# Value weight's low parts on GpSimd, and the second batch's input modulation shared by VectorE and ScalarE

## The edit

The four low parts of the value weight move from VectorE to GpSimd: the first two ahead of the key low parts of batch 0, the third and the fourth each ahead of the next key low part. Of the four modulations of batch 1, those of feature tiles 0 and 2 move from ScalarE to VectorE, behind its last query feature of batch 0 and ahead of the output weight's transposes; ScalarE still writes their high parts, and the waits follow.

```diff
+        H_BY_DVE = (("h", 1, 0), ("h", 1, 2))
...
                     if key[0] == "h":
-                        use_split(key, act_at)
+                        use_split(key, dve_at if key in H_BY_DVE else act_at)
...
 # tensor: wait_tr
+                elif old in H_BY_DVE:
+                    pe.wait_ge(val_dve, dve_at[old] + 1)
                 else:
                     pe.wait_ge(val_act, act_at[old] + 1)
...
 # scalar: modulate
                     key = (kind, b, kt)
+                    if key in H_BY_DVE:
+                        to_hi(key)
+                        continue
                     act.wait_ge(tr_full, tr_at[key] + 1)
...
 # vector
+            def modulate(key):
+
+                dve.wait_ge(tr_full, tr_at[key] + 1)
+                wait_val(key)
+                nc.vector.tensor_scalar(val_tile(key), tr[tr_at[key] % 2][:, :], modc[:, 1, key[2], key[1]:key[1] + 1],
+                                        modc[:, 0, key[2], key[1]:key[1] + 1], ALU.mult, ALU.add).then_inc(val_dve, 1)
...
                         if t < TT - 1:
                             weight_transpose(VW, t + 1)
-                        if t >= 1:
-                            weight_to_lo(VW, t - 1)
...
-                if b == 0:
-                    weight_to_lo(VW, TT - 1)
-                else:
+                if b >= 1:
                     attention(b - 1, 0)
                 feature(("k", b, TT - 1))
...
                 feature(("q", b, TT - 1))
+                if b == 0:
+                    for key in H_BY_DVE:
+                        modulate(key)
...
 # gpsimd
             for b in range(NB):
+                if b == 0:
+                    weight_to_lo(VW, 0)
+                    weight_to_lo(VW, 1)
                 for t in range(TT):
+                    if b == 0 and t >= 2:
+                        weight_to_lo(VW, t)
                     if t >= 1:
                         to_lo(("k", b, t - 1))
```

## The program it belongs to

```python
mod = (silu(c) @ wmod).reshape(4, 6, 1, 512)
sa, ca, ga, sb, cb, gb = mod[:, 0], mod[:, 1], ...       # ga, gb: magnitude held at 0.25 or more
h = layernorm(x) * (1 + ca) + sa
# linear attention, 16 heads of 32
q, k, v = (heads(h @ w.T + bias) for each)
qp, kp = elu(q) + 1, elu(k) + 1
kv = einsum('bhsd,bhse->bhde', kp, v)
z = einsum('bhsd,bhd->bhs', qp, kp.sum(axis=2))[..., None]
attn = einsum('bhsd,bhde->bhse', qp, kv) / (z + 1e-6)
x = x + ga * (attn @ o_w.T + o_b)
h = layernorm(x) * (1 + cb) + sb
x = x + gb * (fwht(silu(h @ W1.T) * (h @ W3.T)) @ W2.T)  # fwht: Walsh-Hadamard transform over 2048
```

## Baseline

| | |
|---|---|
| measured, median of 3 | 821.93 us (821.34 to 822.23) |
| the profiled execution's own time | 822.31 us |
| its span in the trace | 820.6 us |
| mean granted TensorE clock | 0.981 |
| TensorE matmul busy | 770.8 us (94%) |
| VectorE busy | 610.3 us (74%) |
| GpSimd busy | 466.1 us (57%) |
| ScalarE busy | 353.3 us (43%) |
| loads into `wmx`, 1024 KB each | median 6.2 us from issue to landing |

### One profiled run, no edit

The page is one execution under the profiler, slowest core; times in us unless marked ns, Lnnn a source line. Parts: engine busy times, 40 slices in busy tenths (PEclk is TensorE's granted clock), DMA queues, the critical chain, the costliest instruction groups (busy, mean ns, idle before and its releaser), DMA issues. The chain is left out here.

```text
span 820.6 us, 10308 instructions
## 1 busy us (share of the span) xinstructions
PE 770.8 (94%) x3429; PEld 611.9 (75%) x3429; DVE 610.3 (74%) x885; ACT 353.3 (43%) x592; POOL 466.1 (57%) x352
## 2 busy tenths in 40 slices
PE   6898999999998699999999999978999999999996
PEld 3674786786786487778888888856788888888884
DVE  5877574784787669989879778798757767766757
ACT  3646655656556345453543524332333333233220
POOL 4437427636636848727536545778663554455476
PEclk9998999999999899999999999998999999999998
DMA  8864313513652374334335224202342242241042
GB/s 243 156 171 143 122 53 105 165 52 98 195 105 65 111 193 93 92 113 80 105 75 127 74 58 102 91 14 106 74 96 72 39 100 72 34 102 52 0 154 103
DMA packets 201319, 82.17 MB, mean 100 GB/s; under 512 B 174764, under 2 KB 176816, under 8 KB 201272
## 3 DMA queue, kind: packets, MB, share of 16 engines
q1 hardware_dynamic: 184760, 77.40, 36.0%
q10 hardware_dynamic: 16512, 4.19, 2.3%
HBM read 61.61 MB, written 19.94 MB: 99 GB/s over the span
## 5 line engine op out<-in xcount | busy, mean ns | idle before, releaser
L671 PE MATMUL bank<-bx_hi,aw_hi 128*128 128x512 f32 x452 | 176.7, 391 | 4.3 <-DVE u L1811 3.2
L673 PE MATMUL bank<-bx_hi,aw_lo 128*128 128x512 f32 x452 | 176.5, 390 | 0.0
L672 PE MATMUL bank<-bx_lo,aw_hi 128*128 128x512 f32 x452 | 176.3, 390 | 0.0
L671 PE MATMUL bank<-f_hi,hd_hi 128*128 128x512 f32 x256 | 104.0, 406 | 11.2 <-DVE g L1878 6.6
L672 PE MATMUL bank<-f_lo,hd_hi 128*128 128x512 f32 x256 | 102.4, 400 | 0.0
L671 PEld LDWEIGHTS bank<-bx_hi,aw_hi 128*128 128x128 f32 x452 | 84.9, 188 | 23.4 <-issue 5.5
L673 PE MATMUL bank<-f_hi,hd_lo 128*128 128x512 f32 x256 | 102.1, 399 | 0.0
L2023 POOL TENSOR_TENSOR aw_lo<-ftr,aw_hi 128x512 fp32r<-128x512 f32 x74 | 100.5, 1372 | 0.1
L672 PEld LDWEIGHTS bank<-bx_lo,aw_hi 128*128 128x128 f32 x452 | 85.0, 188 | 18.1
L673 PEld LDWEIGHTS bank<-bx_hi,aw_lo 128*128 128x128 f32 x452 | 84.9, 188 | 18.0
L1811 DVE TENSOR_TENSOR u<-bank,u 128x512 f32<-128x512 f32 x120 | 80.3, 682 | 19.7 <-PE bank L673 19.7
(11 more groups left out here) (210 smaller groups left out, 1663.4 us busy)
## 6 DMA issues: line engine op xcount, KB each, us to landing
fraw<-in_L_ffn_W_dram SPq DMA_DIRECT2D x448, 32.0 KB, 1.9
wmx<-in_L_wmod_dram SPq DMA_DIRECT2D x4, 1024.0 KB, 6.2
c_raw<-in_L_ffn_W_dram SPq DMA_DIRECT2D x16, 256.0 KB
xt<-_attn_hidden_states_dram SPq DMA_DIRECT2D x16, 256.0 KB, 2.8
w_hadamard_scratch<-c_out ACTq DMA_DIRECT2D x8, 512.0 KB, 4.3
x_scratch<-xt SPq DMA_DIRECT2D x16, 256.0 KB, 2.1
f2raw<-w_hadamard_scratch SPq DMA_DIRECT2D x8, 512.0 KB, 3.6
xp<-x_scratch SPq DMA_DIRECT2D x16, 256.0 KB, 2.8
```

Source lines behind the costliest of these rows:

```text
L671: nc.tensor.matmul(o, l_hi, r_hi, start=first, stop=False)
L672: nc.tensor.matmul(o, l_hi, r_lo, start=False, stop=False)
L673: return nc.tensor.matmul(o, l_lo, r_hi, start=False, stop=last)
```

## Measured

The kernel needs nearly the same time, 0.5% more.

The changed kernel takes 825.51 us, median of 8 runs (823.12 to 828.06), beside 821.61 us before (8 runs, 819.92 to 822.32). The ratio is 1.005, with a 95% interval of 1.003 to 1.0071: slower by about 4 us, and outside the range of 820.3 to 823.3. The profiled execution of the changed kernel took 828.06 us, the longest of its eight, with a span of 826.3 us; that of before had 820.6. So this pair of traces shows 5.7 us, more than the typical loss: 5.1 us of it are there by VectorE's reciprocal for batch 1 (82.89 us, before 77.76), and the last 0.6 us came behind it and are not explained.

A forecast was written before the change was run, and what follows sets the result against it. TensorE was taken to set the time almost everywhere (770.8 of 820.6 us busy). Value parts 0, at worst minus 0.7 us, and modulation 0.2 to 0.7 gained summed to about 0.3 saved: 821.6 us, 8 in 10 between 820.3 and 823.3.

The forecast's parts named there:

- The first two fit into idle time before 31.5 us: Value weight's low parts on GpSimd: the first two are made in its idle time before 31.5 us.
- The fourth lands where it did, or 0.6 us later: Value weight's last low part on GpSimd: done at 37.2 us, VectorE's was at 37.06; 0.6 later if feature operations intervene.
- the worst case: Value low parts on GpSimd: the place gives 0, at worst a loss of 0.7 us, if VectorE's features get between.
- Splitting the modulation is worth 0.2 to 0.7 us: Batch 1 modulation shared by VectorE and ScalarE: next transposes 0.7 to 0.8 us earlier, part perhaps waited away; gain 0.2 to 0.7.
- The feared collision: Load into the output weight transposes' buffer starts 3.3 us later, misses batch two's modulation products; with fourth part slipping, about 824.0 us.
- At most 4.3 us is on offer: TensorE's waits at both places: 1.6 us for value low parts, 2.7 us for ScalarE to empty transpose banks.

## Review

### Why the prediction was wrong

The forecast was 821.6 us; the kernel took 825.51.

**The main cause.** The value weight's last low part came about 3 us later than before (40.02 us against 37.05, where the whole trace was 0.5 us later), because GpSimd made it behind two key low parts in a queue that started late. TensorE waited 3.8 us for these parts instead of 1.6 and then ran at half clock, so that fifteen matmuls took 6.38 us instead of 3.53. Those two terms, 2.2 and 2.85 us, make 5.05 of the 5.11 us that the traces show lost between VectorE's first key bias of batch 0 and its first query feature. The same stretch is the value stage in what follows. With the value low parts on GpSimd alone the kernel took 1.0052 of the time before (1.0033 to 1.0072), as slow as with the whole change (1.005). With all four of them ahead of the key low parts and the rest of the change kept, it took 0.9986 (0.9972 to 1.0). The place behind the key parts is what hurts.

**"The first two fit into idle time before 31.5 us": this step failed.** The trace of before showed GpSimd idle for 7.48 us ahead of its first key low part, released by ScalarE, and the forecast took that for free time. In the program, a wait for the loads of the value and the output bias stands ahead of the batch loop; before, it ended earlier than the key part's own wait and left no mark in the profile. The bias landed at 31.19 us in the changed kernel, and the first two value parts were done at 34.19. With that wait alone moved to the output bias's first use they were done at 31.23, and the ratio fell from 1.005 (1.003 to 1.0071) to 1.0019 (1.0005 to 1.0032). The wait could have been found in the program, and its end in the trace of before: the output bias was issued at 24.0 us and took 5.4 us to land, near 29.4, too late for two parts by 31.5. In the changed kernel it was issued at 24.9 and took 6.3 us, which makes the 31.2.

**"The fourth lands where it did, or 0.6 us later": right for the queue, wrong for its start.** The forecast added four GpSimd operations, 5.7 us, to a start at 31.52 and came to 37.2 us. The first of the four started at 34.16, they took 5.86 us, and the end was 40.02. With the bias wait out of the way it was 38.60, in a run that was 0.69 us behind the kernel before at its first key bias (26.02 against 25.33). The rest, 0.7 us, is the worst case that had been named. GpSimd's operations took 1.7 to 1.84 us rather than 1.28 where VectorE's key features ran beside them, and two features took 2.96 us on VectorE instead of about 0.7 each. The Trainium skill says in "SBUF — State Buffer", section "Who interferes with whom", that a VectorE instruction with two SBUF inputs contends with a GpSimd instruction that reads SBUF, and that the ports they share are an exclusive lock. The rows agree: a feature reads two SBUF tiles, and so does a low part; the second feature ended at 37.66 us, 0.5 behind GpSimd's third value part (37.13), and the low part begun at 37.09 ended 1.15 us behind the feature (38.81). No run takes this contention out, so what it costs is not shown separately.

**Left out: the clock. This step failed too.** The worst case counted only microseconds of waiting, 0.7. In the traces of the changed kernel the granted clock fell to 0.50 from 40 to 46 us, behind two waits of 1.8 and 1.9 us with three matmuls between them; in the kernel with the bias wait moved it fell behind a single wait of 2.4 us. Before, with one wait of 1.64 us here, it stayed at 1.00. A stall added by itself, 3.4 us long and with no work moved, cost 6.2 us of time (ratio 1.0079, 1.0063 to 1.0094). The trace of the kernel before held the warning, further down, where TensorE waited for a transpose bank and ran at 0.50 behind it (its timeline, then the view of stretches):

```profile
67.79 1.09 PE L714 MATMUL bank<-ident,xa 128*128 128x128 f32 x4 [2.54 <-ACT val L1073]
```

```profile
68.00:74.00 6.00, 5.82 (x15) 1.98 (x15) 2.64 (x5) 5.91 (x11) 5.57 (x5) 0.50 0.86 298
```

The fall isn't certain: with the low parts alone moved, the profiled run waited 2.7 us in two pieces, the longer of 2.4, kept the full clock and was the fastest of its six, 823.5 us. That fits the wide spread of the changed kernel, 823.1 to 828.1 us, but the clock in this stretch was seen only in the profiled runs.

**"Splitting the modulation is worth 0.2 to 0.7 us": right.** From VectorE's last query feature to its next reciprocal it took 11.63 us with the split, and 12.14 without it. The order of times agrees across all traces: 12.14 or 12.15 in the three kernels without the split, 11.60 to 11.63 in the five with it. With the split alone the kernel took 0.999 of the time before (0.9977 to 1.0003), so the gain shows in the traces and not in the times. The mechanism was the one forecast. Counted from the last query feature, TensorE's next transposes began 0.61 us earlier (1.56 us behind it, before 2.17), where 0.7 to 0.8 had been forecast. Part of that was waited away: VectorE's gate work stood behind the output weight's transposes, which had moved back by 3.3 us, and began only 0.17 us earlier (6.29, before 6.46). TensorE's waits for the transpose banks, 2.7 us before, were still 2.5 in sum: the first shrank from 2.54 to 1.93, and the second grew from 0.15 to 0.61, since the transposes ahead of it ran at full clock this time (0.63 us for four, before 1.09). Without the split, and at full clock, the two were 2.54 and 0.61 (the trace of the kernel before with only a stall added). The feared collision with the late load into the transposes' buffer did not come: no wait of TensorE for a load shows between 30 and 84 us.

**"At most 4.3 us is on offer": the first 1.6 of it was not there.** With all four value parts first, TensorE's wait fell to 0.7 us and another 0.2 us, and the value stage got no shorter (28.72 us, before 28.73). ScalarE emptied the first value bank at 40.00 us, before at 39.32, since in its program that stands behind the last key's high part, and that had to wait for the key low parts, which now came last. With the bias wait moved as well the stage took 28.25 us, 0.5 less than before, which the times don't resolve (0.9993, 0.9984 to 1.0003). A wait read from the profile is only worth as much as the next wait behind it leaves.

What stays open: how much of the typical loss of 4 us is stall and how much is clock. Two traces show the ends: with the value part alone, 1.3 us more in the value stage in a run of 823.5 us, and with the whole change, 5.1 us more in one of 828.06 us. The 3.8 us between them are 2.8 us of clock and 1.1 us of low parts that came later, as the output bias landed 1.1 us later. So when it lands is a second thing that varies from run to run: in the eight traces it came between 3.7 and 6.3 us after VectorE's first key bias operation.

### What to carry to other kernels

Before work is put into an engine's idle time, read the engine's program from its last operation to the place of the new one: a wait that another wait hides has no row in the profile, and the moved work will stand behind it. When work is moved to a queue that serves several consumers, put first what the critical engine needs next and ask for the last item's end, not the first's. And don't price a stall of TensorE by its length alone: look in the trace of before for what the granted clock does behind stalls of that size.

### What the runs showed of the hardware

- A stall of 3.4 us in a stream of 128x512 matmuls cost 6.2 us of the kernel's time, and 5.6 us in the trace. Behind it nine matmuls ran at half clock, one every 0.43 us (granted clock 0.50, 1.2 GHz) instead of every 0.23. The same half clock followed a wait of 2.40 us in one trace (value parts on GpSimd, bias wait moved), and not one of 2.40 us in another (value parts alone moved); one of 1.64 us in the kernel before didn't bring it.
- The half clock showed no cost in a stretch that VectorE's chain sets. With the modulation split alone the granted clock was 0.50 from 70 to 72 us, in the whole change it was 1.00 from 66 to 84 us, and the stretch from the last query feature to the reciprocal took 11.63 us in both.
- A GpSimd low part of 128x512 took 1.28 us alone and up to 1.84 us beside VectorE's features; the four of the value weight in a row, beside features, took 5.95 us.
